# Similarities moved between a convolution's products, in a clustering and 1x1-convolution kernel

### What does this kernel compute?

```python
sim = jnp.einsum('bchw,nc->bnhw', _l2_normalize(features, axis=1), _l2_normalize(centroids, axis=1))
idx = jnp.argmax(sim, axis=1)
mask = jax.nn.one_hot(idx, N, axis=1, dtype=features.dtype)
sum_x = jnp.einsum('bnhw,bchw->bnc', mask, features)
count = jnp.sum(mask, axis=(2, 3))[:, :, None]
cent = sum_x / jnp.maximum(count, 1.0)
delta = jnp.einsum('bnhw,bnc->bchw', mask, cent) - features
alpha = jnp.exp(-jnp.mean(jnp.square(delta), axis=1, keepdims=True))
x = features + alpha * delta
out = jnp.einsum('bchw,oc->bohw', x, fc_w[:, :, 0, 0]) + fc_b[None, :, None, None]
return jax.nn.relu(out)
```

### What was edited?

In every step but those of the first and last image's ends, TensorE no longer does the similarities of a block after the transposes of y. It does those of the next block one step early: one similarity product (two matmuls in the trace) after each of the convolution's last eight products. The sums follow the transposes of y. VectorE makes y_lo behind the mask and no longer ahead of the maximum. On the sync queue, the store of a block's result stands two steps later in the program and ahead of the step's load, so that a load isn't held up by the store of the same step. The loops keep a second group of the images, and the last group of the last image, outside.

```diff
@@ sync engine @@
             def step(b, j, u):
                 i = nth(b, j, u)
+
+                if live(b, j, u, 0) and live(b, j, u, STORE + 2):
+                    if isinstance(j, int) and j * U + u < U + 2:
+                        store(b - 2, GROUPS - 2 + (j * U + u + 2) // U, (u + 2) % U)
+                    else:
+                        store(b - 1, j - 2 + (u + 2) // U, (u + 2) % U)
                 if live(b, j, u, 0):
...
-                if live(b, j, u, STORE):
-                    n = i - STORE
...
@@ vector engine @@
-                if live(b, j, u, CONV):
-                    n = i - CONV
-
-                    if live(b, j, u, 0):
-                        dve.wait_ge(s_index, done(i - 1))
-                    if behind(b, j, u, CONV + 1):
-                        dve.wait_ge(s_conv, done(n - 1, OC))
-                    for k in range(KC):
-                        dve.wait_ge(s_y_hi, done(n, KC) - KC + k + 1)
-                        nc.vector.tensor_tensor(y_lo[:, k], yt_ps[:, k], y_hi[:, k].bitcast(FP32),
-                                                ALU.subtract).then_inc(s_y_lo, 1)
...
                     dve.wait_ge(s_sim, done(i))
-                    if alone(b, j, u) and behind(b, j, u, 1):
+
+                    if behind(b, j, u, 1):
                         dve.wait_ge(s_index, done(i - 1))
...
                     nc.vector.tensor_tensor(mask[:, :, :], order[:, :, :], per_class(found[:, :, 0]), ALU.is_equal).then_inc(s_mask, 1)
+                if live(b, j, u, CONV):
+                    n = i - CONV
+                    if behind(b, j, u, CONV + 1):
+                        dve.wait_ge(s_conv, done(n - 1, OC))
+                    for k in range(KC):
+                        dve.wait_ge(s_y_hi, done(n, KC) - KC + k + 1)
+                        nc.vector.tensor_tensor(y_lo[:, k], yt_ps[:, k], y_hi[:, k].bitcast(FP32),
+                                                ALU.subtract).then_inc(s_y_lo, 1)
@@ tensor engine @@
+            def similarity(tile, place, t, k):
+
+                return nc.tensor.matmul(tile[:, t, :], place[:, k, t * P:(t + 1) * P], class_t[:, k, :],
+                                        start=(k == 0), stop=(k == KC - 1))
...
-                if closes(b, j, u) and not alone(b, j, u):
-                    sums(b, j, u)
-                if live(b, j, u, 0):
+                if live(b, j, u, 0) and not taken(b, j, u):
...
-                if not alone(b, j, u) and not closes(b, j, u):
+                if not alone(b, j, u):
                     sums(b, j, u)
...
+                    following = takes(b, j, u)
+                    place = stage_of(b, (u + 1) % U)
                     for k in range(KC):
                         pe.wait_ge(s_y_hi, done(n, KC) - KC + k + 1)
+                        if k == KC - 1 and following:
+                            pe.wait_ge(s_load[(u + 1) % U], landed(b * GROUPS + j + (u + 1) // U))
+                            pe.wait_ge(s_found, done(i))
                         for o in range(OC):
-                            for w in (w_hi, w_lo):
+                            for h, w in enumerate((w_hi, w_lo)):
                                 nc.tensor.matmul(conv_ps[:, o], w[:, k, o * P:(o + 1) * P], y_hi[:, k],
                                                  start=(k == 0 and w is w_hi), stop=False)
+                                if k == KC - 1 and following:
+                                    similarity(sim_ps, place, o, h)
                     for k in range(KC):
                         pe.wait_ge(s_y_lo, done(n, KC) - KC + k + 1)
                         for o in range(OC):
@@
                             if k == KC - 1:
                                 last.then_inc(s_conv, 1)
-
-            schedule(pe, step)
+                            if following:
+                                last = similarity(sim_ps, place, OC + k, o)
+                    if following:
+                        last.then_inc(s_sim, 1)
+
+            schedule(pe, step, last_apart=True)
```

More of the change, by code:

```diff
@@ L163, in live, with schedule @@
             return b < B or lag >= BLOCKS
-        def schedule(eng, step, end_in_full=False):
+        def schedule(eng, step, end_in_full=False, apart=1, last_apart=False):
             def group(b, j):
@@ L170, in group, with image_steps @@
                     step(b, j, u)
-            def image_steps(b):
-                group(b, 0)
-                with eng.Fori(1, GROUPS) as j:
+            def image_steps(b, end=GROUPS):
+                for j in range(apart):
+                    group(b, j)
+                with eng.Fori(apart, end) as j:
                     group(b, j)
@@ L178, in schedule @@
             image_steps(1)
-            with eng.Fori(2, B) as b:
+            with eng.Fori(2, B - 1 if last_apart else B) as b:
                 image_steps(b)
+            if last_apart:
+                image_steps(B - 1, GROUPS - 1)
+                group(B - 1, GROUPS - 1)
             if end_in_full:
@@ L197, in closes, with taken, takes @@
             return isinstance(j, int) and j == 0 and u == 0 and live(b, j, u, 1)
+        def taken(b, j, u):
+            return live(b, j, u, 0) and live(b, j, u, CONV + 1)
+        def takes(b, j, u):
+            last = isinstance(b, int) and b == B - 1 and isinstance(j, int) and j == GROUPS - 1 and u == U - 1
+            return live(b, j, u, 0) and live(b, j, u, CONV) and not last
         def first_image(b):
@@ L266, in _, with store @@
             sp.dma_start(cent_in, centroids).then_inc(s_cent, 16)
+            def store(b2, j2, u2):
+                sp.wait_ge(s_result, done(nth(b2, j2, u2), OC))
+                sp.dma_start(out_v[b2, :, :, bass.ds((j2 * U + u2) * PIX, PIX)], result[:, u2 % 2]
+                             ).then_inc(s_store[u2 % 2], 16)
             def step(b, j, u):
                 i = nth(b, j, u)
+                if live(b, j, u, 0) and live(b, j, u, STORE + 2):
[3 more added lines that the diff above has]
+                        store(b - 1, j - 2 + (u + 2) // U, (u + 2) % U)
                 if live(b, j, u, 0):
@@ L282, in step @@
                                  allow_slow_non_contiguous=True).then_inc(s_in, 16)
-                if live(b, j, u, STORE):
-                    n = i - STORE
[L285 to L290, removed]
+                if tail(b, j, u) and isinstance(j, int) and j == 0:
+                    if u == 0:
+                        store(b - 2, GROUPS - 1 - 1, U - 2)
+                        store(b - 2, GROUPS - 1 - 1, U - 1)
+                    store(b - 2, GROUPS - 1, u)
+                elif tail(b, j, u):
+                    store(b - 1, j - 1, u)
+            schedule(sp, step, apart=2)
             for slot in range(2):
@@ L632, in step @@
                         for k in range(KC):
-                            last = nc.tensor.matmul(sim_of(b, j, u)[:, t, :], stage_of(b, u)[:, k, t * P:(t + 1) * P], class_t[:, k, :],
-                                                    start=(k == 0), stop=(k == KC - 1))
+                            last = similarity(sim_of(b, j, u), stage_of(b, u), t, k)
                     last.then_inc(s_sim, 1)
```

### What does the profiler show before the change?

One profiled execution on the slowest core, in us unless ns is written; L12 is line 12 of the kernel. 1 busy time (PEld: TensorE's weight loads), 2 busy tenths in 40 slices (PEclk: granted clock), 3 DMA queues, 4 the chain that ended last, 5 costly groups with the idle time before them and its releaser, 6 DMA issues.

```text
span 3811.0 us, 95152 instructions
## 1 busy us (share of the span) xinstructions
PE 3768.6 (99%) x26742; PEld 3431.7 (90%) x26742; DVE 3636.3 (95%) x9299; ACT 3134.6 (82%) x8259; POOL 2235.2 (59%) x2539
## 2 busy tenths in 40 slices
PE   9899999999999999999999999999999999999988
PEld 9899999999999999999999999999999999999966
DVE  7899999999999999999999999999999999999987
ACT  5688888888888888888888888888888888888888
POOL 0465666656666565666656666566665656656554
PEclk9999999999999999999999999999999999999999
DMA  5566766667666666666667666676666666666654
GB/s 152 158 217 207 222 216 218 218 211 222 215 216 215 214 220 216 217 218 215 219 206 226 215 216 218 210 223 217 218 218 211 221 215 216 215 214 221 215 168 164
DMA packets 376728, 803.24 MB, mean 211 GB/s; under 512 B 49200, under 2 KB 49792, under 8 KB 376704
## 3 DMA queue, kind: packets, MB, share of 16 engines
q1 hardware_dynamic: 279168, 537.28, 46.1%
q0 software_dynamic: 97536, 265.68, 20.3%
HBM read 533.02 MB, written 269.75 MB: 211 GB/s over the span
## 4 chain that ended last, share of the span: by engine, by line
PE 91%; ACT 2%; DVE 2%; issue 1%; DMA 0%; DVEq 0%; POOL 0%; ACTq 0%; POOLq 0%
PE conv_ps L668 23%; PE sim_bank L633 22%; PE conv_ps L673 12%; PE yt_ps L621 11%; PE xt_ps L651 11%; PE sum_bank L564 6%; PE sum_bank L566 6%; ACT square L406 1%; DVE blend L531 1%; ACT y_hi L389 1%; DVE found L513 0%; DMA blend<-centre_table,rows 0%; ACT alpha L411 0%; DVE top L509 0%; ACT result L381 0%
## 5 line engine op out<-in xcount | busy, mean ns | idle before, releaser
L351 POOL DMA_INDIRECT blend<-centre_table,rows x1923 | 1882.2, 979 | 551.8 <-issue 529.0
L633 PE MATMUL sim_bank<-class_t,stage 128*128 128x80 f32 x7792 | 934.1, 273 | 0.9 <-DVE class_t L457 0.5
L633 PEld LDWEIGHTS sim_bank<-class_t,stage 128*128 128x128 f32 x7792 | 911.8, 192 | 1.9 <-issue 0.8
L531 DVE SCALAR_TENSOR_TENSOR blend<-blend,alpha,image 128x256 f32<-128x256 f32 x2048 | 856.8, 476 | 17.6 <-ACT alpha L411 17.6
L668 PE MATMUL conv_ps<-y_hi,w_hi 128*128 128x512 f32 x2048 | 858.4, 419 | 9.1 <-ACT y_hi L389 9.1
L406 ACT ACTIVATE square<-blend 128x256 bf16<-128x256 f32 x2048 | 831.1, 427 | 14.8 <-DVE blend L487 13.6
L381 ACT ACTIVATE result<-conv_ps,bias 128x512 f32<-128x512 f32 x1024 | 648.6, 685 | 231.6 <-PE conv_ps L673 231.5
L668 PE MATMUL conv_ps<-y_hi,w_lo 128*128 128x512 f32 x2048 | 810.1, 396 | 0.0
L423 ACT ACTIVATE image<-xt_ps 128x1024 f32 (+1 forms) x495 | 508.1, 1026 | 339.6 <-PE xt_ps L651 338.1
L497 DVE TENSOR_TENSOR y_lo<-yt_ps,y_hi 128x512 fp32r<-128x512 f32 x1024 | 658.8, 685 | 12.7 <-ACT y_hi L389 12.6
L472 DVE TENSOR_TENSOR x_lo<-xt_ps,x_hi 128x1024 fp32r<-128x1024 f32 x495 | 606.0, 1224 | 35.0 <-ACT x_hi L427 14.2
(11 more groups left out here) (81 smaller groups left out, 4031.7 us busy)
## 6 DMA issues: line engine op xcount, KB each, us to landing
out_dram<-result SPq DMA_DIRECT2D x512, 512.0 KB
stage<-in_x_dram SPq DMA_DIRECT2D x496, 512.0 KB, 4.7
blend<-centre_table,rows POOLq DMA_INDIRECT x1923, 3.6
blend<-in_x_dram SPq DMA_DIRECT2D x16, 512.0 KB, 3.7
blend<-centre_table,index POOLq DMA_INDIRECT x93, 2.8
centre_table<-centre POOLq DMA_DIRECT2D x16, 80.0 KB, 2.0
blend<-in_L_conv_fc_w_dram SPq DMA_DIRECT2D x1, 256.0 KB, 4.2
blend<-in_L_conv_centroids_dram SPq DMA_DIRECT2D x1, 80.0 KB, 2.0
```

Of the source, the lines that this page charges most:

```text
L351: pool.indirect_dma_start(blend[:, u, t, :], None, table, bass.IndirectOffsetOnAxis(place[:, t:t + 1], 0)).then_inc(s_gather[u], 16)
L531: last = nc.vector.scalar_tensor_tensor(blend[:, slot, t], blend[:, slot, t], alpha[:, u % 2, t:t + 1], place[:, t], ALU.mult, ALU.add)
L633: last = nc.tensor.matmul(sim_of(b, j, u)[:, t, :], stage_of(b, u)[:, k, t * P:(t + 1) * P], class_t[:, k, :], start=(k == 0), stop=(k == ...
```

### How long did it take before?

| | |
|---|---|
| time, median of 3 runs | 3811.75 us (3808.35 to 3813.41) |
| time of the profiled execution | 3812.82 us |
| its span | 3811.0 us |
| PE (TensorE matmul) busy | 3768.6 us (99%) |
| PEld (TensorE weight load) busy | 3431.7 us (90%) |
| DVE (VectorE) busy | 3636.3 us (95%) |
| ACT (ScalarE) busy | 3134.6 us (82%) |
| POOL (GpSimd) busy | 2235.2 us (59%) |
| chain of work that ended last | PE 91%, ACT 2%, DVE 2%, issue 1% |
| of it, by line | conv L668 23%, similarities L633 22%, conv L673 12%, yt L621 11%, xt L651 11%, sums L564 and L566 6% each |
| granted TensorE clock | 0.998 of full speed |

### Faster or slower?

The edit hardly moved the run time (+0.17%).

| | before | after |
|---|---|---|
| median of 13 runs each | 3812.49 us (3808.06 to 3814.45) | 3817.85 us (3815.59 to 3821.35) |
| ratio after to before | | 1.0017, 95% interval 1.0009 to 1.0025 |
| span of the profiled execution | 3811.0 us | 3813.8 us |

The account below looks back on a forecast made before the run. TensorE was taken to bound the kernel at about 7.27 us a step, with VectorE's floor at 7.05 us. Of 0.16 us saved by pairs, 0.12 us over 480 steps made 58 us less: 3755 us, range 3690 to 3865.

Parts of the forecast that it names:

- TensorE bounds the kernel: Whole kernel: TensorE busy 99% of the span, the chain of waits 91% on it, about 7.27 us a step.
- VectorE would hold a faster TensorE at 7.05 us a step: VectorE's round from x_lo to x_lo takes 7.05 us, leaving at most some 0.2 us a step to gain.
- The similarity matmuls at 106 ns: 16 similarity matmuls a step, 1.70 us: each of 80 columns probably held by its own load of weights.
- The sums behind the transposes of y: Sums follow the 0.93 us transposes and wait for x_lo, 1.22 us; costs little unless VectorE becomes the bound.
- Its last sentence on the mechanism: If loads merely shift from one short matmul to the next, nothing changes; chance of the same time 0.20.
- I count on a saving of 20 ns for a pair: Similarity pairs between convolution products: 20 ns saved each, not 50; 8 x 0.02 = 0.16 us a step.
- The forecast of 58 us less: Whole kernel: 480 steps x 0.12 us saved, giving about 3755 us.
- The rival: Eight products a step pay part of 0.09 us behind short matmuls, pairs save nothing: near 3870 us; slower 0.30.
- slack by my count: Waits for the class and y_lo were said to have slack; no size given.

### Why was the prediction wrong?

**The main cause: each round of a product and two similarity matmuls takes as long interleaved as apart.** Between the products it is 0.453 us, apart 0.233 + 2 x 0.112 = 0.457 us, and the usual step stayed at 7.26 us. In these traces, that with 64 weight columns apart, a matmul's place on TensorE is as long as the longer of two things, its own streaming and the load of the weights behind it. A product streams for 0.23 us and hides whichever load of 0.11 us comes next. It did that before, when the next load was another product's. Once a similarity's load takes that place, the product's own load stands open behind a short matmul. Two open loads of 0.11 us for each product, before and after.

That this is so, and isn't a fixed price of a matmul or the price of its columns, two runs show. With the similarities between the products streaming 40 instead of 80 columns the kernel took 3817.5 us, as the changed kernel did. With 80 instead of 128 weight columns, and all 80 streamed columns, a round fell from 0.453 to 0.417 us and the kernel to 3717.9 us; the 80 columns themselves therefore stream in 0.07 us or less. With the interleaving alone taken back, the 16 similarities in one row behind the products, the usual step was 0.027 us shorter and the kernel took 3811.8 us, as long as the kernel before (ratio 1.0000, 0.9991 to 1.0009).

On the price of a load, the Trainium skill, "TensorE: Matmul & The Clock Gate", section "LDWEIGHTS (loading the stationary operand)", gives columns / 1.2 in ns, by which a load of 128 columns is estimated at 107 ns and one of 80 at 67 ns. The traces agree, with 0.11 and 0.07 us. The Trainium skill's table at the head of the same page, row "Engine queue depth", says that TensorE pulls loads of weights ahead of matmuls in flight, from a window 64 deep. In these traces only the next load runs ahead, and the second one of a pair starts when the first matmul of the pair does.

**What the prediction had right.**
- TensorE bounds the kernel, and VectorE would hold a faster TensorE at 7.05 us a step: with the cheaper loads the step was 7.05 us.
- The similarity matmuls at 106 ns (0.111 us by their loads) are held by a load and not by their 80 columns.
- The sums behind the transposes of y cost nothing in a usual step: TensorE begins them 0.79 us after the first of those transposes and waits for no x_lo, since VectorE is ahead.
- Its last sentence on the mechanism, that nothing changes if loads are only shifted from one short matmul to the next, is what happened. It was given a chance of 0.2.

**The step that failed.** "I count on a saving of 20 ns for a pair" was not worked out from a row. The argument stood one clause earlier, where the product behind the pair was said to have only a short matmul to hide its own load, and it should have been counted to its end: one load hidden more, one hidden less, 0. The measured term is 0.457 - 0.453 = 0.004 us for a pair at best, and one of the eight rounds took 0.487 us, so that eight rounds are 7 x 0.453 + 0.487 = 3.66 us, and apart 8 x 0.457 = 3.66 us: nothing. Against the run with the interleaving alone taken back it is a loss of 0.027 us a step. The forecast of 58 us less rested on this term alone; it also counted 0.12 us a step of the 0.16 us, without a reason given.

**The slower side.** The rival charged each product behind a short matmul up to 0.09 us more, since the first product behind the transposes shows 0.32 us and the others 0.23 us; its time of 3870 us lay outside the stated range. That price was misread. In the kernel before, the last transpose ahead of that product shows 0.03 us instead of 0.11 us, so the two together take 0.35 us against 0.34 us. The boundary between the recorded starts has moved, and no time is lost. The interleaved products show 0.31 us in the same way, and the round is still 0.453 us.

What the profiles do show longer is a wait that the prediction passed over with "slack by my count", a count that it didn't show and that named no step at the head of an image. There VectorE now reaches the first difference to the new centres before the gathered rows are there and waits 1.09 us in the mean (nothing before, in 12 of 14 images). Two things changed. One load of x, no longer behind a store, now goes out 0.9 us ahead of the table's write and not 5.0 us behind it, and the write lands after 3.1 and not 2.0 us. And y_lo, 1.2 us of VectorE's work, no longer stands between that difference and the search for the class, for which TensorE's products now wait in the same step. That step takes 7.75 to 8.28 us instead of 7.3 us, and an image 233.4 instead of 232.9 us. This accounts for the 2.9 us between the two profiled spans; of the 5.4 us between the medians some 0.9 us lie outside the span, and the rest is not attributed. The load's share was tested: held back by about 3 us, it let the table land after 2.0 us, but the gathers then took 1.0 us longer, and 0.20 of the 0.48 us were regained (3813.8 us in all, not clearly apart from the changed kernel). Putting the search ahead of that difference only moved the wait to the next step (3819.6 us).

The traces allow an estimate of the table's share. All times are medians from the issue of the table's write. The fourth gather goes out at 7.91 us (before the change at 6.56 us), VectorE could use its rows 4.61 us later, and it comes for them at 11.4 us. With the fourth gather at 6.56 us the rows would be there at 11.2 us, ahead of it. So the 1.35 us by which the gathers are late can by themselves account for the wait of 1.09 us. No run shows it without a load among the gathers, and so how large the table's share is stays open.

### What carries over to other kernels?

Before long and short matmuls are mixed to hide loads, count the open loads in both orders: for each matmul take the longer of its streaming and the next load, and sum. Here the sum was right for the usual rounds, with 128 and with 80 weight columns, and not for those with 64. Where long ones already hide a load each, a new order hides nothing more; a narrower stationary operand, or fewer loads, does. Account for the steps at the head of each outer loop apart from the usual one: what is slack in 30 steps may be the only buffer in the one that waits for a chain of DMAs.

### What did the runs show of the hardware that had not been expected?

- Stationary operands of 64 columns between those of 128 end the hiding of loads: the 64-column load starts 0.42 us behind the product's instead of 0.11 us, a round of three takes 0.707 us instead of 0.453 us, and the kernel 4745 us. With 80 columns between those of 128 the hiding stays (0.417 us).
- A load of 128 fp32r columns takes as long as one of 128 fp32 columns, 0.11 us.
- A write of 80 KB issued 0.9 us behind a load of 512 KB on another queue lands after 3.1 us; 2.7 us behind it, or 2.2 us ahead of it (in 13 of 14 images), after 2.0 us.
